# Attention scores and readout as single float32 products in place of three products of two-part splits

### What does this kernel compute?

```python
def xattn(h, ctx, mask):
    scores = einsum('bsd,bmd->bsm', h, ctx) / sqrt(D)
    scores = where(mask[:, None, :], scores, -1e30)
    attn = softmax(scores, axis=-1)
    readout = einsum('bsm,bmd->bsd', attn, ctx)
    return where(any(mask, axis=-1)[:, None, None], readout, 0)

def bitlinear(x, w):      # x rounded to 8 bits by row, w to -1, 0, 1 by its mean magnitude
    ...

x = x + tanh(g_xattn[0]) * xattn(layernorm(x), ctx, mask)
x = x + tanh(g_ffn[0]) * bitlinear(gelu(bitlinear(layernorm(x), w1)), w2)
```

### Which lines change?

Scores and readout each become one chain of matmuls on plain float32 operands. The high and low tiles give way to one float32 tile each for xsT, cT and ET; the readout reads the context from the tile that the DMA filled. On ACT the copies of xsT, of the second half of cT and of c go away; the copies of the first half of cT and of ET stay. On DVE the subtractions for cT, xsT and ET go away, and DVE now copies xsT and the second half of cT from PSUM. GpSimd no longer computes the low part of c. On PE the three pieces of a product now stand at one place of the list, and some ordering waits are renamed.

```diff
-        xsT_hi = sb("xsT_hi", [P, 2, KD, RT * P], F32R)
-        xsT_lo = sb("xsT_lo", [P, 2, KD, RT * P], F32R)
-        cT_hi = sb("cT_hi", [P, 2, KD, M], F32R)
-        cT_lo = sb("cT_lo", [P, 2, KD, M], F32R)
-        c_hi = sb("c_hi", [P, 2, MT, D], F32R)
-        c_lo = sb("c_lo", [P, 2, MT, D], F32R)
+        xsT = sb("xsT", [P, 2, KD, RT * P], F32)
+        cT = sb("cT", [P, 2, KD, M], F32)
...
-        ET_hi = sb("ET_hi", [P, EBUF, MT * P], F32R)
-        ET_lo = sb("ET_lo", [P, EBUF, MT * P], F32R)
+        ET = sb("ET", [P, EBUF, MT * P], F32)
...
-            def split_c_lo(b):
-                pool.wait_ge(c_hi_ok, b + 1)
-                pool.tensor_tensor(c_lo[:, b % 2, :, :], c_sb[:, b, :, :], c_hi[:, b % 2, :, :].bitcast(F32),
-                                   ALU.subtract).then_inc(c_lo_ok, 1)
...
+            def copy_cT_first(b):
+                act.wait_ge(c_tr, KD * b + 1)
                 if b >= 2:
                     act.wait_ge(scores_mm, RT * (b - 1))
+                act.activation(cT[:, b % 2, 0, :], psum[:, CTX_BANK[b][0], :], ACT.Copy).then_inc(cT_first_ok, 1)
...
+            def copy_xsT(b):
+                dve.wait_ge(xs_tr, b + 1)
+                if b >= 2:
+                    dve.wait_ge(scores_mm, RT * (b - 1))
+                dve.tensor_copy(xsT[:, b % 2, :, :], psum[:, XS_BANK[b], :].rearrange("p (k r) -> p k r", k=KD))\
+                    .then_inc(xsT_ok, 1)
+
+            def copy_cT_second(b):
+                dve.wait_ge(c_tr, KD * b + 2)
+                if b >= 2:
+                    dve.wait_ge(scores_mm, RT * (b - 1))
+                dve.tensor_copy(cT[:, b % 2, 1, :], psum[:, CTX_BANK[b][1], :]).then_inc(cT_second_ok, 1)
...
+            def scores(t):
                 b, rows = t // RT, slice((t % RT) * P, (t % RT + 1) * P)
+                pe.wait_ge(xsT_ok, b + 1)
                 for k in range(KD):
+                    pe.wait_ge((cT_first_ok, cT_second_ok)[k], b + 1)
+                    last = pe.matmul(psum[:, SCORE_BANK[t], :], xsT[:, b % 2, k, rows], cT[:, b % 2, k, :],
+                                     start=(k == 0), stop=(k == KD - 1))
                 last.then_inc(scores_mm, 1)
...
+            def readout(t):
+                pe.wait_ge(ET_ok, t + 1)
                 for j in range(MT):
+                    last = pe.matmul(psum[:, READOUT_BANK[t], 0:D], ET[:, t % EBUF, j * P:(j + 1) * P],
+                                     c_sb[:, t // RT, j, :], start=(j == 0), stop=(j == MT - 1))
                 last.then_inc(readout_mm, 1)
```

More of the change, by code:

```diff
@@ L179, in gated_block @@
         xs_tr = sem("xs_tr")
-        xsT_hi_ok = sem("xsT_hi_ok")
-        xsT_lo_ok = sem("xsT_lo_ok")
+        xsT_ok = sem("xsT_ok")
         c_tr = sem("c_tr")
[L183 to L186, removed]
+        cT_first_ok = sem("cT_first_ok")
+        cT_second_ok = sem("cT_second_ok")
         scores_mm = sem("scores_mm")
@@ L190, in gated_block @@
         e_tr = sem("e_tr")
-        ET_hi_ok = sem("ET_hi_ok")
-        ET_lo_ok = sem("ET_lo_ok")
+        ET_ok = sem("ET_ok")
         readout_mm = sem("readout_mm")
@@ L379, in _ @@
             ln1_rstd(0)
-            split_c_lo(0)
             ln1_rstd(1)
@@ L383, in _ @@
             normalise(3)
-            split_c_lo(1)
             ln1_rstd(2)
@@ L398, in _ @@
             hidden_descale(0)
-            split_c_lo(2)
             quant1_scale(0)
@@ L402, in _ @@
             quant1(1)
-            split_c_lo(3)
             ln2_moments(1)
@@ L448, in _ @@
         def _(act):
-            def split_xsT_hi(b):
-                act.wait_ge(xs_tr, b + 1)
+            def copy_cT_first(b):
+                act.wait_ge(c_tr, KD * b + 1)
                 if b >= 2:
                     act.wait_ge(scores_mm, RT * (b - 1))
[L454 to L469, removed]
+                act.activation(cT[:, b % 2, 0, :], psum[:, CTX_BANK[b][0], :], ACT.Copy).then_inc(cT_first_ok, 1)
             def mask_to_bias(b):
@@ L485, in exp, with copy_ET @@
                                accum_out=row_sum[:, t:t + 1]).then_inc(exp_ok, 1)
-            def split_ET_hi(t):
+            def copy_ET(t):
                 act.wait_ge(e_tr, t + 1)
@@ L490, in split_ET_hi @@
                     act.wait_ge(readout_mm, t - EBUF + 1)
-                act.activation(ET_hi[:, t % EBUF, :], psum[:, PROB_BANK[t], :], ACT.Copy).then_inc(ET_hi_ok, 1)
+                act.activation(ET[:, t % EBUF, :], psum[:, PROB_BANK[t], :], ACT.Copy).then_inc(ET_ok, 1)
             def weight_abs(i):
@@ L537, in _ @@
             tanh_gates()
[L538 to L543, removed]
+            copy_cT_first(0)
+            copy_cT_first(1)
             mask_to_bias(0)
             mask_to_bias(1)
-            split_cT_hi(1, 1)
             mask_to_bias(2)
             exp(0)
-            split_xsT_hi(1)
             exp(1)
-            split_ET_hi(0)
+            copy_ET(0)
             mask_to_bias(3)
-            split_cT_hi(2, 0)
-            split_ET_hi(1)
+            copy_cT_first(2)
+            copy_ET(1)
             weight_abs(0)
@@ L557, in _ @@
             exp(2)
[L558 to L563, removed]
+            copy_cT_first(3)
+            copy_ET(2)
             exp(3)
-            split_c_hi(2)
-            split_ET_hi(3)
+            copy_ET(3)
             exp(4)
@@ L569, in _ @@
             quant_w1(1)
-            split_ET_hi(4)
+            copy_ET(4)
             exp(5)
-            split_c_hi(3)
-            split_ET_hi(5)
+            copy_ET(5)
             copy_q1T(0)
             exp(6)
-            split_ET_hi(6)
+            copy_ET(6)
             exp(7)
             copy_w2T(0)
-            split_ET_hi(7)
+            copy_ET(7)
             gelu(0)
@@ L735, in _ @@
             ln1_stats(1)
[L736 to L739, removed]
+            copy_cT_second(0)
+            copy_xsT(0)
             mask_and_max(0)
-            split_cT_lo(1, 1)
+            copy_cT_second(1)
             mask_and_max(1)
@@ L744, in _ @@
             readout_scales(0)
[L745 to L748, removed]
+            copy_xsT(1)
             mask_and_max(2)
@@ L755, in _ @@
             weight_mean(1)
-            split_xsT_lo(2)
+            copy_xsT(2)
             mask_and_max(3)
-            split_cT_lo(2, 1)
-            split_xsT_lo(3)
+            copy_cT_second(2)
+            copy_xsT(3)
             row_absmax(0)
@@ L762, in _ @@
             mask_and_max(4)
-            split_ET_lo(2)
             invert_step1(0)
-            split_ET_lo(3)
             mask_and_max(5)
-            split_cT_lo(3, 0)
             add_readout(2)
-            split_cT_lo(3, 1)
-            split_ET_lo(4)
+            copy_cT_second(3)
             add_readout(3)
@@ L774, in _ @@
             add_readout(4)
-            split_ET_lo(5)
             mask_and_max(6)
@@ L782, in _ @@
             copy_w1T(1)
-            split_ET_lo(6)
             invert_step1(1)
             row_absmax(2)
-            split_ET_lo(7)
             readout_scales(3)
@@ L856, in transpose_first_ctx @@
                             last.then_inc(c_tr, 1)
-            def scores_a(t):
+            def scores(t):
                 b, rows = t // RT, slice((t % RT) * P, (t % RT + 1) * P)
-                pe.wait_ge(xsT_hi_ok, b + 1)
+                pe.wait_ge(xsT_ok, b + 1)
                 for k in range(KD):
[L864 to L880, removed]
+                    pe.wait_ge((cT_first_ok, cT_second_ok)[k], b + 1)
+                    last = pe.matmul(psum[:, SCORE_BANK[t], :], xsT[:, b % 2, k, rows], cT[:, b % 2, k, :],
+                                     start=(k == 0), stop=(k == KD - 1))
                 last.then_inc(scores_mm, 1)
@@ L888, in transpose_E @@
                 last.then_inc(e_tr, 1)
-            def readout_a(t):
-                pe.wait_ge(ET_hi_ok, t + 1)
-                pe.wait_ge(c_hi_ok, t // RT + 1)
+            def readout(t):
+                pe.wait_ge(ET_ok, t + 1)
                 for j in range(MT):
[L895 to L908, removed]
+                    last = pe.matmul(psum[:, READOUT_BANK[t], 0:D], ET[:, t % EBUF, j * P:(j + 1) * P],
+                                     c_sb[:, t // RT, j, :], start=(j == 0), stop=(j == MT - 1))
                 last.then_inc(readout_mm, 1)
@@ L977, in _ @@
             transpose_ctx(1, 0)
-            pe.wait_ge(cT_lo_ok, 1)
+            pe.wait_ge(cT_first_ok, 1)
             transpose_ctx(1, 1)
[L980 to L986, removed]
+            pe.wait_ge(cT_first_ok, 1)
+            pe.wait_ge(cT_second_ok, 1)
+            scores(0)
+            scores(1)
             transpose_xs(1)
-            pe.wait_ge(cT_lo_ok, 4)
+            pe.wait_ge(cT_first_ok, 2)
+            pe.wait_ge(cT_second_ok, 2)
             transpose_E(0)
             pe.wait_ge(max_ok, 2)
-            scores_a(2)
-            scores_a(3)
             transpose_ctx(2, 0)
             transpose_E(1)
-            readout_a(0)
-            scores_b(2)
```

(66 more changed lines are left out.)

### What does the profiler show before the change?

How to read it: one execution, slowest core, us unless ns; L and a number is a source line. 1 busy time by engine, 2 the same in 40 slices (tenths; PEclk the granted TensorE clock), 3 DMA queues, 4 the chain that set the end, 5 groups by cost and what they waited for, 6 DMA issues and landing times.

```text
span 64.7 us, 1260 instructions
## 1 busy us (share of the span) xinstructions
PE 55.8 (86%) x382; PEld 43.2 (67%) x384; DVE 52.3 (81%) x141; ACT 50.4 (78%) x75; POOL 45.0 (70%) x89
## 2 busy tenths in 40 slices
PE   2982769889999999999999999999894699989930
PEld 1312568568699998889999898873432557769810
DVE  3033796899995999999998799979899999998440
ACT  0701899999999699789964368998999999999400
POOL 4005198898808699899269988795989999994000
PEclk9999999999999999999999999999999999999999
DMA  0389999999910000000000000000000001022442
GB/s 0 129 166 349 410 374 359 394 408 407 369 41 0 0 15 0 0 0 0 0 5 0 0 10 5 0 0 0 0 0 0 0 22 60 10 81 81 162 162 81
DMA packets 4198, 6.63 MB, mean 103 GB/s; under 512 B 608, under 2 KB 2656, under 8 KB 4192
## 3 DMA queue, kind: packets, MB, share of 16 engines
q1 hardware_dynamic: 3904, 6.55, 28.5%
q10 hardware_dynamic: 288, 0.00, 0.2%
HBM read 5.51 MB, written 1.05 MB: 101 GB/s over the span
## 4 chain that ended last, share of the span: by engine, by line
PE 43%; ACT 25%; DVE 11%; DMA 8%; issue 7%; SPq 1%; ACTq 0%
ACT h L524 9%; DMA c_sb<-in_ctx_dram 8%; PE psum L968 7%; PE psum L907 6%; PE psum L901 5%; PE psum L895 5%; PE psum L886 4%; ACT q2T L531 4%; ACT c_hi L469 3%; PE psum L865 3%; ACT cT_hi L461 3%; PE psum L950 3%; ACT mask_bias L474 2%; PE psum L872 2%; PE psum L879 2%
## 5 line engine op out<-in xcount | busy, mean ns | idle before, releaser
L311 POOL TENSOR_TENSOR c_lo<-c_sb,c_hi 128x1024 fp32r<-128x1024 f32 x4 | 9.6, 2396 | 3.3 <-ACT c_hi L469 3.3
L702 DVE TENSOR_REDUCE absmax<-h 128x1 f32<-128x1024 f32 x8 | 9.5, 1205 | 0.1
L524 ACT ACTIVATE h<-psum,descale 128x1024 f32<-128x1024 f32 x8 | 8.8, 1118 | 0.3 <-PE psum L950 0.3
L968 PE MATMUL psum<-w2T,q2T 128*128 128x256 bf16 x64 | 8.0, 272 | 0.8 <-ACT q2T L531 0.7
L950 PE MATMUL psum<-w1T,q1T 128*128 128x512 bf16 x30 | 7.8, 380 | 0.4 <-ACT h L524 0.2
L375 POOL TENSOR_SCALAR q<-h,qscale 128x1024 int8<-128x1024 f32 x7 | 7.8, 1124 | 0.2
L531 ACT ACTIVATE q2T<-psum 128x1024 bf16<-128x1024 int8 x8 | 7.8, 1049 | 0.0
L968 PEld LDWEIGHTS psum<-w2T,q2T 128*128 128x128 bf16 x64 | 6.0, 97 | 2.2 <-ACT q2T L531 1.3
L484 ACT ACTIVATE E<-E,neg_max 128x512 f32<-128x512 f32 x8 | 5.8, 725 | 1.5 <-DVE neg_max L623 1.5
L491 ACT ACTIVATE ET_hi<-psum 128x512 fp32r<-128x512 f32 x8 | 4.8, 601 | 2.5 <-PE psum L886 2.5
L635 DVE TENSOR_TENSOR cT_lo<-psum,cT_hi 128x512 fp32r<-128x512 f32 x8 | 5.4, 685 | 0.5 <-ACT cT_hi L461 0.5
(11 more groups left out here) (83 smaller groups left out, 144.6 us busy)
## 6 DMA issues: line engine op xcount, KB each, us to landing
w_sb<-in_L_ffn_w_dram SPq DMA_DIRECT2D x2, 1024.0 KB, 9.8
c_sb<-in_ctx_dram SPq DMA_DIRECT2D x3, 512.0 KB, 8.7
x_sb<-in_x_dram SPq DMA_DIRECT2D x4, 256.0 KB, 7.0
out_dram<-x1c SPq DMA_DIRECT2D x8, 128.0 KB, 1.7
c_sb<-in_ctx_dram SPq DMA_DIRECT2D x2, 256.0 KB, 4.9
mask_sb<-in_mask_BxS_bk_dram SPq DMA_DIRECT2D x1, 256.0 KB, 6.3
gates<-in_g_xattn_dram ACTq DMA_DIRECT2D x1, 0.5 KB, 3.7
gates<-in_g_ffn_dram ACTq DMA_DIRECT2D x1, 0.5 KB, 4.9
```

Of the source, the lines that this page charges most:

```text
L311: pool.tensor_tensor(c_lo[:, b % 2, :, :], c_sb[:, b, :, :], c_hi[:, b % 2, :, :].bitcast(F32), ALU.subtract).then_inc(c_lo_ok, 1)
L524: act.activation(h[:, t % HBUF, :], psum[:, n:n + 2, :].rearrange("p a n -> p (a n)"), ACT.Gelu, scale=descale1[:, t:t + 1]).then_inc(gelu ...
L702: dve.tensor_reduce(absmax2[:, t:t + 1], h[:, t % HBUF, :], AX.X, ALU.max, apply_absolute_value=True).then_inc(absmax2_ok, 1)
L968: last = pe.matmul(psum[:, FFN_BANK[t], 0:D], q2T[:, t % HBUF, j * P:(j + 1) * P], w2T[:, j, :], start=(j == 0), stop=(j == HT - 1))
```

### How fast was the old version?

| what | before |
|---|---|
| time, median of 3 runs | 66.6 us (66.45 to 66.76) |
| span of the profiled execution | 64.7 us |
| TensorE matmul (PE) busy | 55.8 us, 86% of the span |
| TensorE weight load (PEld) busy | 43.2 us, 67% |
| VectorE (DVE) busy | 52.3 us, 81% |
| ScalarE (ACT) busy | 50.4 us, 78% |
| GpSimd (POOL) busy | 45.0 us, 70% |
| granted TensorE clock, all 40 slices | full |

### Did it help?

New time over old: 1.0953, so slower.

| what | before | after |
|---|---|---|
| time, median | 66.53 us (66.20 to 66.76, 4 runs) | 72.91 us (72.57 to 73.04, 4 runs) |
| ratio after to before | | 1.0953 (95% interval 1.0903 to 1.1002) |
| span of the profiled execution | 64.7 us | 71.3 us (its own time 73.04 us) |
| TensorE (PE) busy | 55.8 us | 62.8 us |
| DVE busy | 52.3 us | 44.8 us |

The kernel became 6.4 us slower, although three engines lost 7.5 to 9.7 us of work each.

The account below looks back on a forecast made before the run. The prediction took TensorE to bound the kernel where the change acts: 66.6 us, plus 6.2 for sixteen dearer pieces, minus 1.5 for switches, waits and earlier copies, gave 71.3 us, 8 times in 10 between 69.3 and 73.2 us.

Parts of the forecast that it names:

- TensorE limits where the change acts, and the relief of DVE, ACT and GpSimd is off the path: From 13.6 to 39 us TensorE's matmuls are busy 25.29 of 25.4 us; work taken from the other three is mostly off the path.
- A plain matmul is two instructions at about twice the time of a column: On TensorE, a plain float32 matmul is two instructions of 0.86 ns a column against 0.43; 1.76 us per score tile or readout.
- Plus 6.2 us for sixteen pieces: Sixteen score tiles and readouts on TensorE, about 0.4 us more each, nearly all ahead of the second hidden matmul: +6.2 us.
- Minus 1.5 us from fewer switches, shorter waits and earlier copies: Fewer chain switches, short TensorE waits for copies and subtractions, and an earlier start of the first copies give back 1.5 us together.
- the prediction's three sources: Fewer switches between chains, short TensorE waits for copies and subtractions, and earlier first copies: 1.5 us back together.
- The end near 71.3 us: Whole kernel: 66.6 + 6.2 - 1.5 = 71.3 us, 8 times in 10 between 69.3 and 73.2 us; chance of slower 0.85.
- The way to a faster kernel, near 62.5 us, if a plain product streamed at the price of one float32r column: Both instructions stream at 0.235 us per 512 columns; TensorE gains about 0.43 us on each of sixteen pieces; chance of faster 0.12.

### Why was the prediction right, and which steps missed?

The main cause of the measured 6.4 us: a plain float32 product costs TensorE, the engine that limits this kernel, more time than the three float32r chains that it replaces. A score tile went from about 1.39 us to 1.72 us, a readout from about 1.38 to 1.73 us. With three chains run again in place of each plain product in the changed kernel (the low parts left out, and the readouts reading one float32r copy of the first batch's context), it took 68.18 us against 72.91 us, so the price alone is 4.7 us; in two other arrangements of the lists the same exchange was worth 4.7 and 5.5 us. The other 1.7 us come from the new order of TensorE's list together with the copies moved to DVE, less what the relief of the other engines gives.

- **TensorE limits where the change acts, and the relief of DVE, ACT and GpSimd is off the path.** Right in the order of before: with the subtractions and the context copies gone, three chains kept, and order and copies left as before, the kernel took 65.94 us, 0.7% less than before. In the order of the change it isn't so. With all splits kept and only TensorE's list in the new order the kernel took 71.14 us, 4.6 us more than before, half of it (2.3 us) in waits of whole readouts for their low parts; with the light lists in that order it took 68.18 us. So the relief was worth 3.0 us there, and the changed kernel, which has no low parts to wait for, doesn't show those waits.
- **A plain matmul is two instructions at about twice the time of a column.** Right in kind: a score tile shows as four instructions of 0.43 us and 512 columns. The Trainium skill, page "FP8 and Floating Point Precision", section "TensorE Precision Notes", says that true FP32 takes four passes through the array. The runs agree, at 1.72 us against 0.47 us for one float32r chain, a factor of 3.7.
- **Plus 6.2 us for sixteen pieces.** Too large: 4.7 to 5.5 us were measured, 4.7 us in the order of the change. A piece was put at 1.76 us and measured 1.72 to 1.73 us, and the readout of before was read as 1.35 us where its chains take about 1.38 us; by these measured prices 16 x 0.34 us is 5.4 us.
- **Minus 1.5 us from fewer switches, shorter waits and earlier copies.** This step failed, and by its sign: 1.7 us were lost instead (68.18 us with three chains in the changed kernel, against 66.53). There was little to gain: in the 25.4 us in which the prediction itself saw TensorE as the limit, it had been busy for 25.29 us, so only 0.11 us of waits were left there. By the traces, the kernel before filled its wait for the first exponentials and for the third context with the second batch's first score matmuls. That needs those matmuls early in TensorE's list and their xsT early, and the change took away both: DVE copies xsT behind a wait for an exponential, and the scores stand behind a readout. With the order or the copies put back alone the kernel stayed at 73.10 or 72.50 us; with both put back it took 71.40 us. These runs put back the whole order and all the moved copies, so the share of that one wait isn't shown. Of the prediction's three sources, fewer switches weren't measured apart; the waits grew (TensorE's holes from 0.05 to 0.55 us and from 0.03 to 0.40 us in two stretches); and an earlier first copy brought nothing. With the lists of the change and TensorE's old order it started at 7.14 us instead of 7.74 us, but the first scores at 9.58 instead of 9.57 us: ahead of them TensorE waits for the DMA of the second context (0.87 us). The copy of the second batch's xsT came later in the changed kernel, at 15.85 us instead of 13.45 us.
- **The end near 71.3 us.** Measured 72.91 us, inside the stated 69.3 to 73.2 us. The two misses have opposite signs: 1.5 us too much for the price and 3.2 us too little for the rest. With the price as forecast and the second miss as it was, the time would be 66.5 + 6.2 + 1.7 = 74.4 us, outside the range; that the misses partly cancel is luck.
- **The way to a faster kernel, near 62.5 us, if a plain product streamed at the price of one float32r column.** It did not: a piece took 1.72 us, where that way needed 0.94 us. A kernel on one float32r chain, at about a quarter of TensorE's time for a plain product, still took 63.1 to 65.4 us, though with a granted clock that fell in part of the run.

### What carries over to other kernels?

Where TensorE limits, count the column passes of a product before simplifying it: three float32r chains of two-part splits (1.39 us here) cost less than one plain float32 product (1.72 us), and the work that the splits put on other engines costs little as long as it stays off the path: 0.7% in the order of before, 3.0 us in the new order. Work that seems only to be cut in pieces may be what fills a wait; before pieces are joined or a copy is moved to an idler engine, look at which wait each piece covers and at what the copy will stand behind on its new list. When two parts of a change can cause the same loss, undoing each alone may show nothing; undo both.

### What did the runs show of the hardware?

With one float32r chain per product TensorE had holes, and its granted clock fell: from 25 to 28 us it was busy for 1.05 us and ended in an idle stretch of 2.20 us, after which the clock was 0.55 from 28 to 31 us and 0.50, the lower of its two levels (1.2 GHz), from 31 to 35 us, though the engine was then busy all of those 4 us. The Trainium skill, page "TensorE: Matmul & The Clock Gate", section "Part 1: The HAM clock gate (the "warmup" mystery)", says that the gate sets the clock by how busy the engine has been recently; the rows agree. So in this kernel work taken from TensorE came back in part as a slower clock.

The first eight context transposes took 1.94 us in the profiled execution of the changed kernel and 1.30 us in that of the kernel with plain products in TensorE's old order and the same copies on DVE, at a granted clock recorded as 1.00 in both. Later ones of the same shape take 0.11 us each in either. The first scores started 0.74 us apart (10.32 and 9.58 us). A difference of under a microsecond between the spans of two single executions is therefore not read here as an effect of a change.
